# Splitting each layer's projection weights in six parts, spread over two bodies and two engines

## The chip, the cores and the metric

The program runs on one core of a Trainium2 chip, as one launch. The metric is the device time of the program in microseconds (us). Before the change the median of three runs is 2226.67 us (2226.47 to 2230.18).

## What is computed

The input is a batch of 8 sequences of 256 tokens with 128 channels. First comes one global attention block with 16 heads of 8 channels (the first 17% or so of the time; the change does not touch it). Then come six layers, each a windowed attention and a gated feed-forward network, over the same 8 sequences:

```python
def attn_layer(x, Wqkv, qs, ksc, Wo):
    q, k, v = jnp.split(x @ Wqkv, 3, -1)          # Wqkv: 128 x 3072
    q = l2norm(q) * qs
    k = l2norm(k) * ksc
    q = q * cos * scale + rotate_half(q) * sin * scale
    k = k * cos * inv + rotate_half(k) * sin * inv
    return local_attention(q, k, v) @ Wo          # 16 heads of 64, windows of 32
...
for i in range(6):
    x = attn_layer(shift_tokens(x), Wqkv[i], q_scale[i], k_scale[i], Wo[i]) + x
    x = ffn_layer(shift_tokens(x), ln_g[i], ln_b[i], W1[i], b1[i], W2[i], b2[i]) + x
```

All of it is fp32. The kernel multiplies with Wqkv in three products of a shorter fp32 type, fp32r: the weight w is split into a high part wh (w rounded to fp32r) and a low part wl = w - wh, and likewise x into xh and xl; the product is xh*wh + xh*wl + xl*wh.

## The kernel before, in words

`build_layers` (from L641) writes one instruction stream for each engine by hand. The unit of work is a *body*: one step of a software pipeline over 6 layers x 8 sequences = 48 indices n, plus three steps to drain it. Body n does four things at once (the letters are those of the code): F, the projections of sequence n; A, normalisation, scores and weighted values of n-1; C, output projection and mean of n-2; E, the feed-forward network of n-3. Eight bodies make a layer; body 0 of a layer is its first, body 7 its last (B = 8). There are loops in hardware (`Fori`), and the engines meet by semaphores alone.

The projections of a body are eight units of 512 columns for 128 tokens (`raw`, L1216 to L1228; three matmuls each). `UNITS` takes the column blocks in the order q first half, k first half, q second half, k second half, two units (one for each half of the tokens) for each block. Four more such products make the values (`values`, L1230 to L1240): j = 0 and 1 at the end of body n, j = 2 and 3 at the start of body n+1. The products of a unit go to one of two PSUM banks, so that `raw` number u waits until ScalarE has squared and VectorE has rotated unit u-2 (in `need(pe, squared, ...)` and `need(pe, turned, ...)`).

VectorE (DVE) in a body, in this order: `rotate(0)` (L1059), `add_attention` (L1099), `norm_x` (L1109, L1110), `sum_squares(0)` (L1063), `rotate(1)`, a gate, `rotate(2)`, a gate, `center(0)` (L1084, L1085), a gate, `center(1)`, `rotate(3)`, `rotate(4)`, `sum_squares(2)`, `add_ffn`, `deviate`, `take_o(0)` (L1093, L1094), `center(2)`, `take_o(1)`, `center(3)`, `rotate(5)`, `take_o(2)`, `rotate(6)`, `rotate(7)`, `take_o(3)`, two `sum_squares`, and `roots` (the reciprocal roots, L97 to L102). TensorE (PE) ends a body with `transpose_probs(2)`, `raw(6)`, `weigh_values(2)`, `transpose_probs(3)`, `raw(7)`, `weigh_values(3)`, `values(0)`, `variances`, `values(1)`, and starts the next with `values(2)` and `(3)`, the transposes of the attention output, half of the output projection, `raw(0)`, `raw(1)`, the other half, two transposes and a small product, `raw(2)`, then `hidden(0)`, which waits for `norm_x`. `raw(0)` waits for GpSimd (POOL), whose `prepare` (L822 to L825) splits x. After that POOL scales the last body's q and k by the roots (`apply_norms`, L845) and adds the rotated halves (`add_turned`, L836, L837).

The weights of a layer (128 x 3072, 1.5 MB) are loaded into `stage` once for each layer by a DMA of SyncE. That DMA waits for `w_low` of the layer in hand and is issued in body 1 of that layer, some 250 us before its data are used. In body 0 of a layer VectorE splits them, in three parts of 1024 columns, each a cast (L1037, the high part) and a subtraction (L1039, the low part). Part 0 and `scale_rotation` (L1041 to L1048: two products of 256 columns that put the layer's q and k scales into the rotation tables) stand ahead of `rotate(0)`; parts 1 and 2 stand between `sum_squares(0)` and `rotate(1)`. TensorE waits for part 0 at `raw(0)`, for part 1 at `raw(2)` and for part 2 at `values(0)`:

```python
def split(l, t):
    need_apart(dve, *((raw_ready, l * B * NUN) if t < 2 else (v_ready, l * B * NV)))
    at = slice(INNER * t, INNER * t + INNER)
    nc.vector.tensor_copy(wh[:, at], stage[:, at]).then_inc(w_high, 1)
    dve.wait_ge(w_high, l * WPARTS + t + 1)
    nc.vector.tensor_tensor(wl[:, at], stage[:, at], wh[:, at].bitcast(F32), ALU.subtract).then_inc(w_low, 1)
```

VectorE's layer loop holds two copies of the body (body 0 with the splits, and one that runs seven times); the loops of the other engines hold one.

Of the kernel before, what the change touches and what calls it, by code (L numbers as in the profile page):

```python
# [18 lines left out]
ALU = mybir.AluOpType  # L19
# [621 lines left out]
def build_layers(nc, x1, X, idf, idb, stage, w_loaded, w_qkv, qk_scale, w_o, ffn_par, w_1, w_2, rot, w_mask, out):  # L641
# [6 lines left out]
    with ctx:  # L648
# [70 lines left out]
        CONSTS, FFN_PARTS, WPARTS, VMOVES = 3, 3, 3, 3  # L719
# [15 lines left out]
        def layers_begun(n):  # L735
            return (n + B - 1) // B

# [142 lines left out]
        def _(act):  # L880
# [68 lines left out]
            def step(n, b, F, A, C, E):  # L949
                a, t, r = n - 1, n - 2, n - 3  # L950
                bt = (b + B - 2) % B
# [48 lines left out]
                if A:  # L1000
                    copy_pT(a, 1)
                    probs(a, 2)
# [14 lines left out]
            walk(act, top, step)  # L1017
# [7 lines left out]
        def _(dve):  # L1025
# [7 lines left out]
            def split(l, t):  # L1033

                need_apart(dve, *((raw_ready, l * B * NUN) if t < 2 else (v_ready, l * B * NV)))
                at = slice(INNER * t, INNER * t + INNER)
                nc.vector.tensor_copy(wh[:, at], stage[:, at]).then_inc(w_high, 1)  # L1037
                dve.wait_ge(w_high, l * WPARTS + t + 1)
                nc.vector.tensor_tensor(wl[:, at], stage[:, at], wh[:, at].bitcast(F32), ALU.subtract).then_inc(w_low, 1)  # L1039

            def scale_rotation(l):  # L1041
                dve.wait_ge(const_in, 16 * CONSTS)
                for k in range(2):
                    last = nc.vector.tensor_tensor(
                        rots[:, k, :, :, :].rearrange("p i c d -> p (i c) d"), rotb[:, k, :, :, :].rearrange("p i c d -> p (i c) d"),
                        qks[:, bass.ds(l, 1), k, :].to_broadcast([P, 2 * TT, HD]), ALU.mult)
                last.then_inc(rot_ready, 1)
                dve.wait_ge(wmask_ready, 1)  # L1048
                wait_apart(dve, cleared, rot_ready, l + 1)
# [72 lines left out]
            def step(n, b, F, A, C, E, first=None):  # L1122
# [18 lines left out]
                if first is not None:  # L1141
                    split(first, 1)
                    split(first, 2)
# [22 lines left out]
                if A:  # L1166
# [3 lines left out]
                    center(a, 3)  # L1170
                if F:
# [17 lines left out]
            step(0, 0, True, False, False, False, first=0)  # L1189
            step(1, 1, True, True, False, False)  # L1190
            step(2, 2, True, True, True, False)
            with dve.Fori(3, B) as b:
                step(b, b, True, True, True, True)
            with dve.Fori(1, DEPTH) as l:
                step(l * B, 0, True, True, True, True, first=l)
                with dve.Fori(1, B) as b:
                    step(l * B + b, b, True, True, True, True)
            step(LAST, 0, False, True, True, True)
            step(LAST + 1, 1, False, False, True, True)
            step(LAST + 2, 2, False, False, False, True)  # L1200
# [9 lines left out]
        def _(pe):  # L1210
# [5 lines left out]
            def raw(n, l, u):  # L1216
# [3 lines left out]
                if u in (0, 2):  # L1220
# [326 lines left out]
```

## Time and profile before

| | us |
|---|---|
| median of three runs | 2226.67 |
| the profiled execution's own time | 2218.38 |
| span of its trace | 2216.7 |
| TensorE matmul busy | 1950.6 (88%) |
| VectorE busy | 1793.8 (81%) |
| ScalarE busy | 1307.3 (59%) |
| GpSimd busy | 1072.7 (48%) |
| mean granted TensorE clock, share of full | 0.94 |

The layers fill the trace from 365 us to the end. An ordinary body takes 35.3 us. The time is the span plus less than 2 us around it. In timelines a line is one instruction, or several alike; in square brackets stands how long its engine was idle before it, and who released it. [...]

### The profile page before, as it was taken

The numbers are of one execution on the slowest core, as the hardware profiler recorded it, in microseconds if no ns is written. First come the engines' busy times: TensorE is split into PE (matmuls) and PEld (weight loads), VectorE is DVE, ScalarE is ACT, GpSimd is POOL, SyncE is SP. The second block draws the span as 40 slices with busy tenths as digits, with TensorE's granted clock in tenths as the row PEclk, the third lists the DMA queues.
The fourth block names the chain that finished last, engine by engine and source line by source line (L and its number), as shares of the span: only waits on it lengthen the run. The fifth ranks groups of instructions, "written<-read, shape, count | busy, mean of one in ns | idle before, by whom it ended". The sixth has DMA issues, their size and how long they took to land. (4 is left out here: it accounts for less than half of the span.)

```text
span 2216.7 us, 84129 instructions
## 1 busy us (share of the span) xinstructions
PE 1950.6 (88%) x33353; PEld 1557.0 (70%) x33353; DVE 1793.8 (81%) x3277; ACT 1307.3 (59%) x2449; POOL 1072.7 (48%) x1387
## 2 busy tenths in 40 slices
PE   4888842889989999989999899998999998999993
PEld 3555531577877888868888688787788886888872
DVE  6898866778887888888888788888888888888864
ACT  3677641456656566646666556665656664656651
POOL 3000001656565566556556556556556655656630
PEclk8788785999999999999999999999999999999997
DMA  1000001201002011002011011010201100101100
GB/s 64 13 25 22 30 33 37 62 22 30 21 25 65 28 34 29 21 17 71 28 34 34 17 55 44 20 31 17 71 28 34 32 18 17 43 28 34 34 18 19
DMA packets 27854, 72.20 MB, mean 33 GB/s; under 512 B 7139, under 2 KB 12686, under 8 KB 27022
## 3 DMA queue, kind: packets, MB, share of 16 engines
q1 hardware_dynamic: 25726, 70.29, 10.5%
q10 hardware_dynamic: 2064, 1.05, 0.2%
q8 instruction: 40, 0.66, 0.1%
q14 instruction: 24, 0.20, 0.0%
HBM read 21.22 MB, written 5.37 MB: 12 GB/s over the span
## 5 line engine op out<-in xcount | busy, mean ns | idle before, releaser
L1059 DVE TENSOR_TENSOR cs<-rawb,rots 128x1024 f32<-128x1024 f32 x384 | 464.0, 1219 | 119.8 <-ACT sq L888 116.1
L836 POOL TENSOR_TENSOR part<-cs 128x256 f32<-128x256 f32 x384 | 280.7, 731 | 548.4 <-DVE cs L1059 532.8
L845 POOL TENSOR_TENSOR part<-part,nrm 128x512 f32<-128x512 f32 x384 | 401.5, 1071 | 68.4 <-DVE nrm L102 68.4
L888 ACT ACTIVATE sq<-rawb 128x512 f32<-128x512 f32 x384 | 229.0, 596 | 235.4 <-PE rawb L1228 229.1
L837 POOL TENSOR_TENSOR part<-cs 128x256 f32<-128x256 f32 x384 | 280.7, 731 | 0.0
L1226 PE MATMUL rawb<-wh,xh 128*128 128x512 f32 x384 | 190.2, 495 | 92.1 <-DVE wl L1039 52.0
L909 ACT ACTIVATE pr<-pr 128x512 f32<-128x512 f32 x192 | 121.2, 631 | 190.3 <-DVE pr L1085 190.3
L1250 PE MATMUL wide<-idf,part 128*128 128x128 f32 x1536 | 228.4, 277 | 5.6 <-POOL part L845 4.9
L1063 DVE TENSOR_REDUCE nrm<-sq 128x16 f32<-128x1024 f32 x192 | 228.1, 1208 | 0.0
L1284 PEld LDWEIGHTS wide<-V,pT 64*32 64x32 f32 x12288 | 187.5, 106 | 56.6 <-issue 56.6
L1284 PE MATMUL wide<-V,pT 64*32 64x65 f32 x12288 | 215.5, 218 | 9.6 <-issue 4.8
L1264 PEld LDWEIGHTS scb<-kT,qT 64*32 64x32 f32 x12288 | 180.0, 107 | 59.8 <-issue 59.8
L1264 PE MATMUL scb<-kT,qT 64*32 64x64 f32 x12288 | 211.3, 218 | 2.5 <-issue 2.5
L1250 PEld LDWEIGHTS wide<-idf,part 128*128 128x128 f32 x1536 | 183.6, 142 | 34.7 <-POOL part L845 8.6
L1084 DVE TENSOR_REDUCE mx<-scb 128x8 f32<-128x512 f32 x192 | 132.8, 692 | 78.7 <-PE scb L1264 78.5
L1305 PE MATMUL tb<-OT,wo 128*128 128x256 f32 x768 | 185.6, 386 | 0.0
L904 ACT ACTIVATE V<-scb 128x512 f32<-128x512 f32 x192 | 114.9, 599 | 95.1 <-PE scb L1240 95.0
L1226 PEld LDWEIGHTS rawb<-wh,xh 128*128 128x128 f32 x384 | 74.5, 194 | 122.7 <-issue 100.9
L1305 PEld LDWEIGHTS tb<-OT,wo 128*128 128x128 f32 x768 | 145.7, 195 | 20.9
L1228 PE MATMUL rawb<-wh,xl 128*128 128x512 f32 x384 | 156.1, 406 | 0.0
L1227 PE MATMUL rawb<-wl,xh 128*128 128x512 f32 x384 | 155.7, 405 | 0.0
L914 ACT ACTIVATE pT<-scb 128x512 f32<-128x512 f32 x192 | 115.1, 600 | 59.0 <-PE scb L1271 59.0
(208 smaller groups left out, 4046.3 us busy)
## 6 DMA issues: line engine op xcount, KB each, us to landing
V<-V SPq DMA_DIRECT2D x96, 390.0 KB, 4.0
stage<-w_qkv_dram SPq DMA_DIRECT2D x6, 1536.0 KB, 8.7
V<-V SPq DMA_DIRECT2D x48, 130.0 KB, 3.5
scratch<-g_osb SPq DMA_DIRECT2D x8, 512.0 KB, 2.6
wo<-w_o_dram SPq DMA_DIRECT2D x6, 512.0 KB, 9.1
w<-w_dram SPq DMA_DIRECT2D x6, 384.0 KB, 3.1
w<-w_dram SPq DMA_DIRECT2D x6, 192.0 KB, 2.9
g_oc<-scratch SPq DMA_DIRECT2D x32, 32.0 KB
```

The costliest lines, as they stand in the source:

```text
L836: nc.gpsimd.tensor_tensor(dst[:, :, 0, :], c[:, :, 0, :], s[:, :, 1, :], ALU.add)
L837: nc.gpsimd.tensor_tensor(dst[:, :, 1, :], c[:, :, 1, :], s[:, :, 0, :], ALU.add).then_inc(added, 1)
L845: nc.gpsimd.tensor_tensor(p3, p3, nrm[:, 2, UH * u:UH * u + UH].unsqueeze(2).to_broadcast([P, UH, HD]), ALU.mult).then_inc(scaled, 1)
L888: nc.scalar.activation(sq[:, u % RING, :], rawb[:, u % 2, :], ACT.Square).then_inc(squared, 1)
L1059: nc.vector.tensor_tensor(dst, src, tab, ALU.mult).then_inc(turned, 1)
L1063: nc.vector.tensor_reduce(nrm[:, 0, UH * u:UH * u + 2 * UH], sq[:, u % RING:u % RING + 2, :].rearrange("p k (h d) -> p (k h) d", d=HD), AX ...
L1226: mm(ps, x_hi, wh[:, cols], start=True, stop=False)
L1228: mm(ps, x_lo, wh[:, cols], start=False, stop=True).then_inc(raw_ready, 1)
L1250: last = nc.tensor.transpose(wide[:, u % 2, P * c:P * c + P], part[:, u, P * c:P * c + P], idf[:])
L1264: last = mm(scb[m0:m0 + WIN, g % 2, KW * at:KW * at + KW], qT[r0:r0 + HD, c, WIN * u:WIN * u + WIN], kT[r0:r0 + HD, c, WIN * u:WIN * u + K ...
L1284: last = mm(wide[q0:q0 + WIN, u // 4, VW * h:VW * h + VW], pT[k0:k0 + KW, g % 2, at // 2, WIN * h:WIN * h + WIN], V[k0:k0 + KW, at // 2, G ...
L1305: last = mm(tb[:, 1, 0:T], wo[:, c, :], OT[:, c, :], start=c == 0, stop=c == QC - 1)
```

## The change

The weights are split in six parts of 512 columns, in the order in which the units use them (`PARTS`). The high parts are made by ScalarE (`split_high`), the low parts by VectorE (`split_low`). Parts 0 to 2 of a layer are made in the last body of the layer before it, parts 3 to 5 in its own body 0. VectorE does three subtractions in each of these bodies, between `center(3)` and `rotate(5)`. ScalarE does part 3 ahead of `probs(0)` (L909), and parts 4 and 5, and the next layer's 0 to 2, between `copy_pT(1)` (L914) and `probs(2)`. For the first layer all six parts of both kinds stand ahead of its first body. `scale_rotation` stays where it is, and the semaphore `rot_ready` now counts each of its two products. TensorE waits for `w_low` at `raw` 0, 2, 4 and 6 and at `values` 0 and 2 (before: `raw` 0 and 2 and `values` 0). ScalarE and VectorE get a walk of their own (`walk_layers`), whose layer loop holds three copies of the body (0, 1 to 6, 7), with the first and the last layer written out outside it.

```diff
-        CONSTS, FFN_PARTS, WPARTS, VMOVES = 3, 3, 3, 3
+        CONSTS, FFN_PARTS, WPARTS, VMOVES = 3, 3, 6, 3
+
+        PARTS = (0, 2, 1, 3, 4, 5)
...
+        def walk_layers(eng, step):
+
+            step(0, 0, True, False, False, False, first=0)
+            step(1, 1, True, True, False, False)
+            step(2, 2, True, True, True, False)
+            with eng.Fori(3, B - 1) as b:
+                step(b, b, True, True, True, True)
+            step(B - 1, B - 1, True, True, True, True, following=1)
+            with eng.Fori(1, DEPTH - 1) as l:
+                step(l * B, 0, True, True, True, True, first=l)
+                with eng.Fori(1, B - 1) as b:
+                    step(l * B + b, b, True, True, True, True)
+                step(l * B + B - 1, B - 1, True, True, True, True, following=l + 1)
+            step(LAST - B, 0, True, True, True, True, first=DEPTH - 1)
+            with eng.Fori(1, B) as b:
+                step(LAST - B + b, b, True, True, True, True)
...
+            def split_high(l, k):
+
+                if k == 0:
+                    act.wait_ge(w_loaded, 16 * (l + 1))
+                if not isinstance(l, int) or l > 0:
+                    if k < 4:
+                        act.wait_ge(raw_ready, l * B * NUN - NUN + 2 * k + 2)
+                    else:
+                        act.wait_ge(v_ready, l * B * NV - NV + 2 * (k - 4) + 2)
+                at = slice(UW * PARTS[k], UW * PARTS[k] + UW)
+                nc.scalar.activation(wh[:, at], stage[:, at], ACT.Copy).then_inc(w_high, 1)
...
+                if isinstance(first, int) and first == 0:
+                    for k in range(WPARTS):
+                        split_high(0, k)
...
                 if C:
                     align(t, bt)
+                if later:
+                    split_high(first, 3)
                 if A:
                     probs(a, 0)
...
                 if A:
                     copy_pT(a, 1)
+                if later:
+                    split_high(first, 4)
+                    split_high(first, 5)
+                if following is not None:
+                    for k in range(3):
+                        split_high(following, k)
+                if A:
                     probs(a, 2)
...
-            def split(l, t):
...
+            def split_low(l, k):
+                at = slice(UW * PARTS[k], UW * PARTS[k] + UW)
+                dve.wait_ge(w_high, l * WPARTS + k + 1)
                 nc.vector.tensor_tensor(wl[:, at], stage[:, at], wh[:, at].bitcast(F32), ALU.subtract).then_inc(w_low, 1)
...
                 if first is not None:
-                    dve.wait_ge(w_loaded, 16 * (first + 1))
-                    split(first, 0)
-                    scale_rotation(first)
+                    scale_rotation(first, 0)
+                    scale_rotation(first, 1)
...
-                if first is not None:
-                    split(first, 1)
-                    split(first, 2)
...
                     center(a, 3)
+                if later:
+                    for k in range(3, WPARTS):
+                        split_low(first, k)
+                if following is not None:
+                    for k in range(3):
+                        split_low(following, k)
                 if F:
                     rotate(n, 5)
...
-                if u in (0, 2):
+                if u % 2 == 0:
                     pe.wait_ge(w_low, WPARTS * l + 1 + u // 2)
...
                 if j == 0:
-                    pe.wait_ge(w_low, WPARTS * l + 3)
+                    pe.wait_ge(w_low, WPARTS * l + 5)
+                if j == 2:
+                    pe.wait_ge(w_low, WPARTS * layer_of(n) + 6)
```

## Rows read from the trace of the kernel before

**Rows 1.** Stretches: start:end, length, PE, PEld, DVE, ACT, POOL busy, PEclk, DMA, GB/s.

```profile
618.60:653.90 35.30, 33.61 (x657) 27.65 (x655) 30.06 (x49) 23.00 (x42) 21.57 (x28) 1.00 0.09 26
```

**Rows 2.** The same view of the second body 0; the sum over all five.

```profile
950.70:998.60 47.90, 38.93 (x663) 31.90 (x664) 39.16 (x58) 23.08 (x42) 23.39 (x28) 0.89 0.07 19
...
sum 242.00, PE 196.70 PEld 161.05 DVE 196.22 ACT 115.70 POOL 116.95; mean PE 39.34 PEld 32.21 DVE 39.24 ACT 23.14 POOL 23.39
```

**Rows 3.** Timeline of PE in that body 0: `raw(0)` and `raw(2)`.

```profile
954.89 0.77 PE L1226 MATMUL rawb<-wh,xh 128*128 128x512 f32 x1 [5.50 <-DVE wl L1039]
...
965.56 0.57 PE L1226 MATMUL rawb<-wh,xh 128*128 128x512 f32 x1 [4.08 <-DVE wl L1039]
```

**Rows 4.** Timeline of PE in an ordinary body 1: `raw` 0, 2, 6 and 7.

```profile
702.67 0.47 PE L1226 MATMUL rawb<-wh,xh 128*128 128x512 f32 x1 [0.69 <-POOL xl L825]
...
707.10 0.48 PE L1226 MATMUL rawb<-wh,xh 128*128 128x512 f32 x1
...
725.94 0.48 PE L1226 MATMUL rawb<-wh,xh 128*128 128x512 f32 x1
...
728.38 0.48 PE L1226 MATMUL rawb<-wh,xh 128*128 128x512 f32 x1
```

**Rows 5.** Timeline of DVE in the second body 0.

```profile
951.79 0.88 DVE L1037 CAST wh<-stage 128x1024 fp32r<-128x1024 f32 x1 [0.96 <-DVE nrm L102]
952.70 1.95 DVE L1039 TENSOR_TENSOR wl<-stage,wh 128x1024 fp32r<-128x1024 f32 x1
954.57 2.44 DVE L1044 TENSOR_TENSOR rots<-rotb,qks 128x256 f32<-128x256 f32 x2
957.35 1.23 DVE L1059 TENSOR_TENSOR cs<-rawb,rots 128x1024 f32<-128x1024 f32 x1 [0.34 <-ACT sq L888]
...
964.09 1.23 DVE L1039 TENSOR_TENSOR wl<-stage,wh 128x1024 fp32r<-128x1024 f32 x1
```

**Rows 6.** Timeline of DVE in body 1: `rotate(0)`, `add_attention`, `norm_x`; `center(3)`, `rotate(5)`.

```profile
704.44 1.22 DVE L1059 TENSOR_TENSOR cs<-rawb,rots 128x1024 f32<-128x1024 f32 x1 [1.10 <-ACT sq L888]
706.27 0.42 DVE L1099 TENSOR_TENSOR X<-X,tb 128x256 f32 x1 [0.60 <-PE tb L1305]
706.95 0.42 DVE L1109 TENSOR_TENSOR t<-dev,tb 128x256 f32<-128x256 f32 x1 [0.26 <-PE tb L1326]
...
726.38 0.69 DVE L1085 TENSOR_TENSOR pr<-scb,mx 128x512 f32<-128x512 f32 x1
726.99 1.22 DVE L1059 TENSOR_TENSOR cs<-rawb,rots 128x1024 f32<-128x1024 f32 x1
```

**Rows 7.** Timeline of ACT in body 1: `probs(2)`.

```profile
724.85 0.63 ACT L909 ACTIVATE pr<-pr 128x512 f32<-128x512 f32 x1 [3.27 <-DVE pr L1085]
```

**Rows 8.** Timeline of POOL in body 1: the addition that follows `rotate(5)`.

```profile
728.28 0.73 POOL L836 TENSOR_TENSOR part<-cs 128x256 f32<-128x256 f32 x1 [6.74 <-DVE cs L1059]
```

**Rows 9.** Timeline of PE in the first layer, after a short idle.

```profile
400.61 0.50 PE L1226 MATMUL rawb<-wh,xh 128*128 128x512 f32 x1 [2.77 <-POOL xl L825]
```

**Rows 10.** Timeline of ACT as the layers begin: its last copy of the block before.

```profile
364.40 0.60 ACT L387 ACTIVATE X<-g_addb 128x512 f32<-128x512 f32 x1 [0.26 <-PE g_addb L521]
```

**Rows 11.** Timeline of DVE in the first layer's body 0.

```profile
371.30 1.17 DVE L1044 TENSOR_TENSOR rots<-rotb,qks 128x256 f32<-128x256 f32 x2 [2.33 <-DMA part<-w_mask_dram]
...
379.61 0.93 DVE L1037 CAST wh<-stage 128x1024 fp32r<-128x1024 f32 x1
...
383.58 2.35 DVE L1059 TENSOR_TENSOR cs<-rawb,rots 128x1024 f32<-128x1024 f32 x2
```

**Rows 12.** PE's sequencer: semaphore waits of L729; nanoseconds min, median, max.

```profile
L729 PEldq EVENT_SEMAPHORE  x384: 51/51/51, 378.6 to 2122.4; - x192
```

**Rows 13.** Timeline of PE in the first body 0 of a loop.

```profile
688.18 0.31 PE L1284 MATMUL wide<-V,pT 64*32 64x65 f32 x6 [1.00 <-issue]
```

**Rows 14.** DMA from 760 to 2150 us: an instruction queue, and a move of V.

```profile
q14 instruction: 2, 0.02, 0.0%
...
V<-V SPq DMA_DIRECT2D x38, 130.0 KB, 3.5
```

More of the change, by code:

```diff
@@ L736, in layers_begun, with layer_of @@
             return (n + B - 1) // B
+        def layer_of(n):
+            return n // B
+        def walk_layers(eng, step):
[13 more added lines that the diff above has]
+                step(LAST - B + b, b, True, True, True, True)
+            step(LAST, 0, False, True, True, True)
+            step(LAST + 1, 1, False, False, True, True)
+            step(LAST + 2, 2, False, False, False, True)
         def walk(eng, top, step):
@@ L947, in gelu, with step @@
                 nc.scalar.activation(gl[:, j % 2, :], tb[:, j % 2, 0:T], ACT.Gelu, bias=fpar[:, 3 + FC + j:4 + FC + j]).then_inc(gelu_ready, 1)
-            def step(n, b, F, A, C, E):
+            def step(n, b, F, A, C, E, first=None, following=None):
                 a, t, r = n - 1, n - 2, n - 3
+                if isinstance(first, int) and first == 0:
+                    for k in range(WPARTS):
+                        split_high(0, k)
+                later = first is not None and not (isinstance(first, int) and first == 0)
                 bt = (b + B - 2) % B
@@ L1015, in step @@
                     copy_values(n, 1)
-            walk(act, top, step)
+            walk_layers(act, step)
             act.wait_ge(fdev_ready, 1)
@@ L1031, in _, with scale_rotation @@
             step_a, step_e = Steps(dve, a_step), Steps(dve, e_step)
-            def split(l, t):
[L1035 to L1038, printed above, removed]
-                nc.vector.tensor_tensor(wl[:, at], stage[:, at], wh[:, at].bitcast(F32), ALU.subtract).then_inc(w_low, 1)
[L1041 to L1049, printed above, removed]
+            def split_low(l, k):
+                at = slice(UW * PARTS[k], UW * PARTS[k] + UW)
+                dve.wait_ge(w_high, l * WPARTS + k + 1)
+                nc.vector.tensor_tensor(wl[:, at], stage[:, at], wh[:, at].bitcast(F32), ALU.subtract).then_inc(w_low, 1)
+            def scale_rotation(l, k):
+                if k == 0:
+                    dve.wait_ge(const_in, 16 * CONSTS)
+                nc.vector.tensor_tensor(
+                    rots[:, k, :, :, :].rearrange("p i c d -> p (i c) d"), rotb[:, k, :, :, :].rearrange("p i c d -> p (i c) d"),
+                    qks[:, bass.ds(l, 1), k, :].to_broadcast([P, 2 * TT, HD]), ALU.mult).then_inc(rot_ready, 1)
+                if k == 0:
+                    dve.wait_ge(wmask_ready, 1)
+                wait_apart(dve, cleared, rot_ready, 2 * l + k + 1)
             def rotate(n, u):
@@ L1120, in add_ffn, with step @@
                                                ALU.add, ALU.add).then_inc(x_updated, 1)
-            def step(n, b, F, A, C, E, first=None):
+            def step(n, b, F, A, C, E, first=None, following=None):
+                later = first is not None and not (isinstance(first, int) and first == 0)
+                if isinstance(first, int) and first == 0:
+                    for k in range(WPARTS):
+                        split_low(0, k)
                 a, t, r = n - 1, n - 2, n - 3
@@ L1188, in _ @@
             dve.wait_ge(cleared, 1)
[L1189 to L1200, printed above, removed]
+            walk_layers(dve, step)
             step_v.body((LAST + 2) * V_BODY)
```

## The prediction

> **What bounds the kernel now.** I first compared whole bodies. In an ordinary body TensorE (PE) is busy for 33.6 of 35.3 us at the full clock [rows 1]: PE sets the pace, and its queue has almost no slack. The five body 0 of the layers 1 to 5 take 242.0 us together, 48.4 each, with the same PE work [rows 2]. Five ordinary bodies would take 5 x 35.3 = 176.5, so the splits cost 65.5 us there. The mean granted clock of such a body is 0.89 [rows 2].
>
> The timeline of PE in such a body says where it goes: `raw(0)` waits 5.50 us and `raw(2)` 4.08 us, both for the low part on VectorE [rows 3]; in an ordinary body `raw(0)` waits 0.69 and `raw(2)` not at all [rows 4]. That is 5.50 - 0.69 + 4.08 = 8.9 of the mean 13.1 us. [...] The timeline of VectorE shows what it does meanwhile: after 0.96 us of idle the cast 0.88, the subtraction 1.95, two products for the rotation tables 2.44, and a further 0.34 before `rotate(0)` [rows 5].
>
> **The change part by part.**
>
> *Splits out of the head of body 0.* Both waits of PE for VectorE go. With them goes the idle time that took the clock down. Removed: 65.5 us in five bodies. One microsecond of it stays: in the first of them PE stands still for 1.00 us in the middle of `weigh_values(1)`, for nothing the profile names [rows 13]; the layer loop runs there for the first time, and PE's stream stays about as it is. I take 64.5.
>
> *What stays at the head.* `scale_rotation` is still ahead of `rotate(0)`. Ordinarily VectorE is idle 1.10 us before `rotate(0)` [rows 6]. Now it waits 0.96, takes 2.44 for the two products and 0.34 more [rows 5], 3.74 in all: `rotate(0)` is 2.6 us late. `add_attention` and `norm_x` follow it, with 0.60 and 0.26 us of idle of their own [rows 6]; so x is normalised 1.8 us late, and `hidden(0)`, and all of PE behind it, 1.8 us late. `raw(2)` is held up by the same `rotate(0)`, inside that. Bounds: the two products took only 1.17 us at the start of the layers [rows 11], where POOL does not work beside them, which would leave 0.5; if nothing is absorbed, 2.6. In body 0 POOL runs `apply_norms` beside them as before, hence 1.8.
>
> *Subtractions in the tail, in two bodies.* A 512-column subtraction is not in the trace. The nearest rows: 0.69 us for the subtraction of `center(3)` on 512 columns, with 0.61 to the next start [rows 6], and 1.23 for a `split` subtraction of 1024 [rows 5]. I take 0.64 each, 1.9 for three. Upper end: the 1.95 of the one beside POOL against 1.23 [rows 5] makes 1.1 each, 3.3 for three; but POOL is idle for 6.74 us up to the end of `rotate(5)` [rows 8], and stays so, since it waits for just that. `rotate(5)` starts without idle ahead of it [rows 6], so VectorE has no slack there. `raw(7)` needs `rotate(5)`, which ends at 726.99 + 1.22 = 728.21 [rows 6], and starts at 728.38 [rows 4]: PE has none either. So in the last body of a layer PE is 1.9 us late at `raw(7)`. In body 0 `raw(6)` meets a wait first: it started at 725.94 [rows 4], and part 3 is there only after `center(3)` and one subtraction, at about 726.99 + 0.7, so 1.8 late; `raw(7)` then is 1.9 late, and the one delay lies within the other. Two bodies, 3.8 us; behind it `weigh_values(3)` and the roots move by the same, and no more. Lower end zero, if PE had slack that the rows do not show.
>
> *Copies on ScalarE.* Three stand ahead of `probs(2)`, where ScalarE is idle for 3.27 us [rows 7]. The nearest row to a 512-column copy is 0.60 [rows 10], 1.8 for three: hidden, with 1.4 to spare, and ready before VectorE's 726.99. Without that cover they would delay the exponentials by 1.8 in each of ten bodies. The single one ahead of `probs(0)` in body 0 could push a later square by some tenths; I count nothing.
>
> *Sum for one border between layers*: 1.8 + 1.9 + 1.9 = 5.6, for five 28.0.
>
> *The first layer.* All splits now stand ahead of its body 0. ScalarE is free from 365.0 [rows 10]. VectorE used to be idle for 2.33 us before the tables at 371.30, waiting for a DMA [rows 11]. Its old cast and subtraction ahead of them took some 0.88 and 1.23 [rows 5], so 2.1 + 2.33 = 4.4 us are free, and six subtractions need 3.8. Nothing is late. What leaves is the block between 379.61 and 383.58 on VectorE [rows 11]: 4.0 us. PE was waiting for it. Bounds: 2 to 4.
>
> *The new waits of TensorE*: three more in each body. `raw(2)` carries the old one and starts with no idle, like `raw(6)` and `raw(7)`, which do not [rows 4]: zero. Upper end: a wait of the sequencer takes 51 ns [rows 12], 3 x 48 x 0.051 = 7.3 us.
>
> *The clock*: idle of 1.9 us before `raw(7)` is new. After 2.77 us of idle the first matmul took 0.50 us, the full level [rows 9]. So zero; if it fell, some 0.3 us on each of about ten matmuls (0.77 against 0.47, [rows 3, 4]), 3 us in ten bodies, 30 in all.
>
> *SyncE, the stage DMA, POOL*: the load of the next weights waited for `w_low` and is now released later in body 0; but it stands behind the move of V of that same body, which ends in body 1. Nothing moves.
>
> *More code.* The layer loops of VectorE and ScalarE now hold three bodies instead of two and one, with more bodies written out. A first pass can stall as on PE: 1.0 us [rows 13], counted once.
>
> Sum: 64.5 - 28.0 + 4.0 - 1.0 = 39.5 us. The profiled execution would go from 2218.4 to 2178.9. The median of the runs was 8.3 us above that execution, 0.4%; from the median, 2226.7 - 39.5 = 2187.2, which I give.
>
> **The rivals.**
>
> *The longer loops are loaded again at every layer (15%).* From 760 to 2150 us the instruction queue that the trace shows beside PE's moved two packets [rows 14], so the loops of before ran from what was already there. By the program text VectorE's new layer loop has some 345 instructions with its waits and register work, where the old one had some 235. If the jump back to its head then waits for a transfer, the nearest row is the smaller move of V, 3.5 us from issue to landing [rows 14]. It stands ahead of the table products, where no slack is left: 4 x 3.5 = 14 us, time 2201. What speaks against it is that VectorE was idle just 0.96 us at its head with two bodies [rows 5], which tells nothing of three. [...]
>
> *The tail costs more (12%)*: the subtractions at 1.1 us, `scale_rotation` unabsorbed at 2.6: (2 x 3.3 + 2.6) x 5 = 46, time 2205. Against it stands POOL's idle time [rows 8].
>
> *PE absorbs the tail (8%)*: only the head and some of the tail remain, 2 to 3 us a border: time about 2173. For it speaks that a busy share of 33.6 in 35.3 leaves room [rows 1]; against it that the idle seen is in front of `raw(0)` and rides along.
>
> *Nothing is won (4%)*: the two tails and the head together cost what the splits did, 13.1 a border. It takes a fall of the clock in both bodies (2 x 3 us) besides the dearer tail (9.2): time 2222. Against it: [rows 9].
>
> *Slower (3%)*: the engines' code is fetched anew at every body, in the loops of VectorE or ScalarE, so that each of 48 bodies starts late. The break-even is 39.5 / 48 = 0.8 us a body; at the 1.00 us of [rows 13] it costs 48, time 2235. Against it: the inner loops are no longer than before, and ran without transfers [rows 14].
>
> **How the numbers follow.** My forecast has 58%: 2180 to 2196 on its own. The range goes from 2175, where a third of the tail is absorbed and the head costs 0.5, to 2207, which takes in the loading rival and the dearer tail. Outside are the last two rivals and most of the absorbed case. About 0.2%, 4.5 us, is what a measurement of this kernel can tell from no change: faster 0.93, the same 0.04, slower 0.03.
>
> **What would show it.** In the profile of the changed kernel: body 0 takes some 39 us and the last body of a layer 37.2; `raw(0)` waits for POOL with 0.7 us and never for VectorE; the clock stays at 1.00 across borders; L1039's successor takes 0.69; ScalarE's wait at `probs(2)` shrinks from 3.27 to about 1.5; `raw(7)` has about 1.8 us of idle, released by `rotate(5)`. I am wrong if VectorE's idle ahead of the tables grows beyond 2 us (loading), if ordinary bodies leave 35.3, or if matmuls at 0.77 us remain at the borders.

## The result, and the profile after

Four runs of the changed kernel gave a median of 2199.43 us (2192.93 to 2210.22), against 2226.57 for four runs of the kernel before beside them (2223.93 to 2230.18): a ratio of 0.988 (95%: 0.984 to 0.992), 27 us less. The forecast was 2187.2, a gain of 39.5; the range of 2175 to 2207 holds the result. The profiled execution took 2192.93 us with a span of 2191.1, against 2218.38 and 2216.7 before.

From the page of the kernel after: the engines' busy times, then the two queues that load instructions.

```profile
PE 1945.5 (89%) x33353; PEld 1549.4 (71%) x33353; DVE 1771.2 (81%) x3277; ACT 1329.4 (61%) x2485; POOL 1065.2 (49%) x1387
...
q8 instruction: 40, 0.66, 0.1%
q14 instruction: 45, 0.37, 0.1%
```

VectorE lost 23 us of work and ScalarE gained 22, while PE's share hardly moved. The last line has the first hint: between 760 and 2150 us, q14 moved two packets before [rows 14]. Now there are more, as is shown below.

Bodies are measured here from the start of `roots` to the start of the next `roots`. The stretches of the kernel after, in this order: an ordinary body, the last body of layer 1, body 0 of the layers 1, 2, 3, 4 and 5 (columns as in [rows 1]; the third from the end, PEclk, is the granted TensorE clock as a share of full).

```profile
825.40:860.80 35.40, 34.70 (x662) 28.63 (x661) 29.86 (x50) 23.05 (x43) 21.51 (x28) 1.00 0.09 26
...
896.16:933.39 37.23, 35.04 (x662) 28.69 (x661) 31.61 (x53) 24.73 (x46) 21.54 (x28) 1.00 0.09 25
...
644.86:684.03 39.17, 35.23 (x661) 28.48 (x660) 33.67 (x54) 24.60 (x46) 22.03 (x28) 1.00 0.09 26
933.39:977.50 44.11, 37.49 (x661) 30.28 (x660) 32.87 (x54) 24.84 (x46) 21.69 (x28) 0.92 0.08 22
1226.85:1271.04 44.19, 37.52 (x661) 30.29 (x660) 32.88 (x54) 24.82 (x46) 21.68 (x28) 0.92 0.08 22
1520.42:1564.83 44.41, 37.30 (x661) 30.05 (x660) 32.87 (x54) 24.78 (x46) 21.69 (x28) 0.92 0.08 22
1814.20:1853.71 39.51, 35.23 (x661) 28.35 (x660) 34.54 (x54) 24.44 (x46) 22.01 (x28) 1.00 0.08 24
```

The ordinary body is what it was, and the last body has its forecast 37.2. Body 0 comes in two kinds. In the layers 1 and 5 it takes 39.2 and 39.5, near the forecast (39.0). In the layers 2, 3 and 4 it takes 44.2, with a granted clock of 0.92. Just these three are entered by the jump back to the head of the hardware loop over the layers; layer 1 is its first pass, and layer 5 is written out behind it.

The timeline of VectorE, the kernel after: the head of body 0 in layer 1, then in layer 2, and the tail of that body.

```profile
649.88 0.80 DVE L1091 TENSOR_TENSOR rots<-rotb,qks 128x256 f32<-128x256 f32 x1 [0.77 <-DVE nrm L102]
650.91 0.96 DVE L1091 TENSOR_TENSOR rots<-rotb,qks 128x256 f32<-128x256 f32 x1 [0.23 <-DVE rots L1091]
652.17 1.22 DVE L1106 TENSOR_TENSOR cs<-rawb,rots 128x1024 f32<-128x1024 f32 x1 [0.31 <-DVE rots L1091]
...
942.96 0.43 DVE L1091 TENSOR_TENSOR rots<-rotb,qks 128x256 f32<-128x256 f32 x1 [5.32 <-issue]
...
944.33 1.22 DVE L1106 TENSOR_TENSOR cs<-rawb,rots 128x1024 f32<-128x1024 f32 x1 [0.30 <-DVE rots L1091]
...
968.22 1.89 DVE L1086 TENSOR_TENSOR wl<-stage,wh 128x512 fp32r<-128x512 f32 x3
```

Layer 1 reads as forecast. In layer 2 VectorE stands still for 5.32 us ahead of the first table product, for nothing that the profile names but "issue". The last line is the tail: three subtractions in 1.89 us.

The timeline of PE at the same places: `raw(0)`, `raw(2)` and the wait for normalised x in layer 1; `raw(7)` in the last body of that layer; `raw(0)`, `raw(2)` and `raw(6)` in body 0 of layer 2.

```profile
648.38 0.47 PE L1268 MATMUL rawb<-wh,xh 128*128 128x512 f32 x1 [0.72 <-POOL xl L850]
...
653.54 0.47 PE L1268 MATMUL rawb<-wh,xh 128*128 128x512 f32 x1 [0.48 <-DVE cs L1106]
...
655.07 0.67 PE L1382 MATMUL tb<-xn,w 128*128 128x256 f32 x2 [0.58 <-DVE xn L1157]
...
927.31 0.47 PE L1268 MATMUL rawb<-wh,xh 128*128 128x512 f32 x1 [1.53 <-DVE cs L1106]
...
936.90 0.47 PE L1268 MATMUL rawb<-wh,xh 128*128 128x512 f32 x1 [0.70 <-POOL xl L850]
...
945.70 0.77 PE L1268 MATMUL rawb<-wh,xh 128*128 128x512 f32 x1 [4.13 <-DVE cs L1106]
...
969.14 0.47 PE L1268 MATMUL rawb<-wh,xh 128*128 128x512 f32 x1 [1.72 <-DVE wl L1086]
```

`raw(0)` waits only for POOL now, 0.7 us (before 5.50 [rows 3]). Where VectorE stalls, `raw(2)` waits 4.13 us for `rotate(0)` and starts at 0.77 us, where the `raw(2)` of layer 1 took 0.47. The two idle stretches of 1.53 and 1.72 us at the tail left the clock where it was (0.47).

The waits of VectorE over the layers add the stalls up: engine, line, releaser, then total, count, longest.

```profile
DVE rots L1091 <- issue: 16.5, 3, 5.8
```

Three stalls, 16.5 us. In the DMA view, q14 has 18 packets, 0.15 MB in all, between 760 and 1850 us, and three of them fall around this stall: one in each of the stretches 937.5 to 940, 940 to 943 and 943 to 946 us. A packet is 0.37 MB / 45, some 8 KB.

**The account.** I compare the stretch from the first `roots` of the layers to that of body 47, because the block ahead of the layers varies from run to run (those first `roots` began at 392 to 420 us in the profiles of this study). It took 1730.5 us before and 1709.0 after, 21.5 less. By bodies: the five body 0 were 49.6, 47.9, 48.8, 47.3 and 48.6 (242.1) and are 211.4, which saves 30.7; the last bodies of five layers cost 2.7 for layer 0 (38.10 against 35.37) and 4 x 1.88 = 7.5; body 3 of layer 0 saves 1.5. Sum 22.0. Outside that stretch, the first body of layer 0 saves 4.3, the block ahead of it 1.3, and the drain of the pipeline (from the `roots` of body 47 to the end) costs 1.6. Together, from the measured 21.5, 25.5, the difference of the two profiled executions.

### The profile page after: what moved, and what is told of

It is laid out like the page before. It is cut to its first block and busy times, and to the rows that moved or that the text cites. A ratio compares the mean times of both kernels' runs of the same rounds, so it can differ in the third digit from the quotient of the medians.

```text
span 2191.1 us, 84107 instructions
## 1 busy us (share of the span) xinstructions
PE 1945.5 (89%) x33353; PEld 1549.4 (71%) x33353; DVE 1771.2 (81%) x3277; ACT 1329.4 (61%) x2485; POOL 1065.2 (49%) x1387
## 5 line engine op out<-in xcount | busy, mean ns | idle before, releaser
L870 POOL TENSOR_TENSOR part<-part,nrm 128x512 f32<-128x512 f32 x384 | 393.5, 1051 | 68.6 <-DVE nrm L102 68.6
L1349 PE MATMUL tb<-OT,wo 128*128 128x256 f32 x768 | 181.2, 379 | 0.0
```

The costliest lines, as they stand in the source:

```text
L870: nc.gpsimd.tensor_tensor(p3, p3, nrm[:, 2, UH * u:UH * u + UH].unsqueeze(2).to_broadcast([P, UH, HD]), ALU.mult).then_inc(scaled, 1)
L1349: last = mm(tb[:, 1, 0:T], wo[:, c, :], OT[:, c, :], start=c == 0, stop=c == QC - 1)
```

## The experiments

Two theories stood for the missing 12 us. **The jump back of VectorE:** its layer loop of three bodies does not stay loaded, and three jumps fetch it anew. **Another cause at that border:** ScalarE's loop, which grew too, or a wait of the step that the profile doesn't name. A further question was what the tails are worth. "Stretch" below is always the one from the first `roots` to those of body 47; the changed kernel has 1709.0.

### The layer loop written out, for VectorE alone and for ScalarE alone

```diff
-            with eng.Fori(1, DEPTH - 1) as l:
-                step(l * B, 0, True, True, True, True, first=l)
-                with eng.Fori(1, B - 1) as b:
-                    step(l * B + b, b, True, True, True, True)
-                step(l * B + B - 1, B - 1, True, True, True, True, following=l + 1)
+            for l in range(1, DEPTH - 1):
+                step(l * B, 0, True, True, True, True, first=l)
+                with eng.Fori(1, B - 1) as b:
+                    step(b + l * B, b, True, True, True, True)
+                step(l * B + B - 1, B - 1, True, True, True, True, following=l + 1)
```

Only the loop over four layers becomes straight code; the loop over six bodies within each layer stays. For VectorE:

> VectorE's layer loop written out for the layers 1 to 4 (the inner loop of six bodies stays), nothing else changed. Theory A (the jump back to the head of a long loop waits for its code): the bodies 0 of layers 2 to 4 fall from 44.1 to 44.4 us to the 39.2 to 39.5 of layers 1 and 5, VectorE's 5.3 us idle before the first table product is gone, the time falls by 3 x 4.9 = 14.7 us to about 2185. Theory B (the 5 us come from the table products or their waits, whatever the code's place): bodies 0 stay at 44, no gain. Theory C (all new code stalls at first use): 2 to 5 us more in each layer, slower.

For ScalarE, with VectorE left in its loop:

> ScalarE's layer loop written out instead of VectorE's. Theory A: the stall is VectorE's own, bodies 0 of layers 2 to 4 stay at 44 us, time as the changed kernel's, about 2199. If ScalarE's reload is what holds the border up (it also loads code there), they fall by some us.

With VectorE written out: 2186.53 us (2181.14 to 2191.09), ratio 0.981 (0.976 to 0.987), stretch 1689.5. The five body 0 take 40.28, 37.52, 37.54, 37.54 and 39.94; in the first and the last of them the clock fell for a short time, which the next section takes up. Its stretches: the last body of layer 1, body 0 of layer 2, body 0 of layer 5.

```profile
904.47:941.70 37.23, 34.23 (x658) 28.69 (x661) 31.69 (x52) 24.69 (x46) 21.58 (x28) 1.00 0.09 25
...
941.70:979.23 37.53, 34.01 (x657) 28.42 (x660) 33.30 (x55) 24.58 (x46) 21.92 (x28) 1.00 0.09 25
...
1802.41:1842.35 39.94, 35.72 (x657) 29.67 (x660) 33.53 (x54) 24.46 (x46) 21.98 (x28) 0.96 0.08 24
```

No wait of VectorE ahead of the tables is put down to issue any more, and the last body keeps its 37.23. The theory that new straight code stalls at its first use falls with it: VectorE's code of the layers 2 to 4 runs once each, q14 moves two packets for each of these layers (6 from 930 to 1810 us), and nothing waits. With ScalarE written out: one run, 2205.26 us; the stall is where it was. Its last bodies take 38.14 to 38.16 in every layer, 0.9 more than in the loop, and its stretch is 1717.8, 8.8 longer. The first line below is the waits of VectorE in that kernel, the second its body 0 of layer 2.

```profile
DVE rots L1098 <- issue: 16.3, 3, 5.5
```

```profile
944.28:988.75 44.47, 36.70 (x657) 29.97 (x660) 32.92 (x55) 24.44 (x46) 21.73 (x28) 0.92 0.08 22
```

So the stall hangs on VectorE's stream alone. ScalarE's loop loads nothing at that border, other than the expectation has it: in the two padded kernels without a stall (next section), where ScalarE keeps its loop, q14 moves no packet from 930 to 1810 us. Written out, the middle layers are even better than an undisturbed body 0 of the changed kernel, 37.53 against 39.2. Its timeline shows the two table products as one line without a gap, each 0.80 us, where the loop had 0.80 and 0.96 with 0.23 and 0.31 between (above).

```profile
946.05 1.61 DVE L1098 TENSOR_TENSOR rots<-rotb,qks 128x256 f32<-128x256 f32 x2
```

In the loop these operands' addresses hang on the layer number in a register; written out they are constants. No run separates that from the other effects of writing the loop out.

### The same loop, moved in memory

Packets of 8 KB moved around the stall (above). If the stall is a wait for them, its length may change with the place at which the loop begins. Extra waits on a semaphore that has long been reached stand ahead of the first body, so that all code behind them is shifted. Where one wait stood, 49, 97 and 193 stand now. On that line the traces have 24, 48 and 96 instructions (EVENT_SEMAPHORE, 50 ns each on the median) and none in the kernel without them; so these are what was added.

```diff
-            dve.wait_ge(cleared, 1)
+            for _ in range(49):
+                dve.wait_ge(cleared, 1)
             walk_layers(dve, step)
```

> [...]

> [...] Theory B (tables or waits are at fault) and a theory by the loop's length alone (338 is over what is held): 44 us stays, time 2200.

> [...] A theory by which any padding helps: 38.6 to 40.0 us as with 24 and 48.

By theory A, with blocks of code counted from the start of the program, I expected body 0 at 44 us and the stall with 24 added, 39.3 us, no stall and a time of some 2185 with 48, and 44 us and the stall again with 96; by theory B 44 us with 24 and with 48.

| instructions added | us | stretch | body 0 of layers 1 to 5 | stall | q14 packets, 930 to 1810 us |
|---|---|---|---|---|---|
| 0 | 2199.43 | 1709.0 | 39.2, 44.1, 44.2, 44.4, 39.5 | 5.3 to 5.8 us, three times | 15 |
| 24 | 2190.91 (one run) | 1695.6 | 40.9, 38.6, 40.0, 38.6, 39.5 | none | 0 |
| 48 | 2192.02 | 1698.8 | 41.0, 38.6, 40.0, 39.8, 40.9 | none | 0 |
| 96 | 2219.28 (one run) | 1707.4 | 39.2, 44.0, 43.6, 42.3, 39.5 | 3.3 us on the mean, three times | 16 |

The 2219.28 of the last is not the price of the stall: its layers began late, at 420 us. With 48 the ratio to the kernel before is 0.983 (0.977 to 0.988). The last column is from the DMA view of that stretch of time, which takes in all three jumps: with 24 and 48 added it has no line for q14, with 0 and 96 added it has these:

```profile
q14 instruction: 15, 0.12, 0.0%
```

```profile
q14 instruction: 16, 0.13, 0.0%
```

The waits of VectorE ahead of the tables, with 48 added and then with 96:

```profile
DVE rots L1091 <- DVE nrm L102: 2.7, 5, 0.7
```

```profile
DVE rots L1091 <- issue: 9.8, 3, 3.5
```

The unstalled bodies differ too, by 1.4 us and more, and these runs show why: the clock. PE with 24 added, `raw(6)` and `raw(7)` in body 0 of layer 2 (38.60 us), then in body 0 of layer 3 (40.04 us):

```profile
976.38 0.47 PE L1269 MATMUL rawb<-wh,xh 128*128 128x512 f32 x1 [1.72 <-DVE wl L1086]
...
978.70 0.48 PE L1269 MATMUL rawb<-wh,xh 128*128 128x512 f32 x1
```

```profile
1264.36 0.47 PE L1269 MATMUL rawb<-wh,xh 128*128 128x512 f32 x1 [1.72 <-DVE wl L1086]
...
1267.88 0.78 PE L1269 MATMUL rawb<-wh,xh 128*128 128x512 f32 x1
```

The waits are the same to a hundredth, and the first matmul behind them is at the full level in both. In layer 3 the clock falls just after it (0.96 over the body, against 1.00), and the body is 1.4 longer. So the idle time of 1.7 us that this change puts ahead of `raw(6)` can cost the clock. It does so in two of the five body 0 with 24 added, in four with 48, in two with VectorE written out (the 40.28 and the 39.94), and in the changed kernel in none. With 48 four falls of 1.4 us make some 5.6 of the 7 us by which it came out above the expected 2185.

### ScalarE's part of the work given back to VectorE

On the kernel with VectorE written out, the high parts too are made by VectorE, each directly ahead of its subtraction.

```diff
-                    split_high(first, 3)
...
             def split_low(l, k):
+                if k == 0:
+                    dve.wait_ge(w_loaded, 16 * (l + 1))
...
+                nc.vector.tensor_copy(wh[:, at], stage[:, at]).then_inc(w_high, 1)
                 dve.wait_ge(w_high, l * WPARTS + k + 1)
```

> On e1 (VectorE's layer loop written out), the high parts are made by VectorE again, each ahead of its low part, in the same places in the tails. Theory: VectorE has no slack there, so each 512-column cast (half of the 0.68 us for 1024, and a wait for itself) adds 0.4 to 0.5 us, 1.2 to 1.5 in each of ten bodies: body 7 from 37.2 to 38.5, bodies 0 from 37.5 to 38.8, some 13 us slower than e1. Rival: the ScalarE copies bought nothing since PE waits for the place of the work alone: same as e1.

One run, 2206.53 us, 20 more than the median without the edit; stretch 1716.6, 27.1 more. The last bodies take 38.61 to 38.62 in the layers 1 to 4, as expected (1.4 more). Body 0 takes 42.8 to 43.1 in the layers 2 to 5, where 38.8 was expected. PE in this kernel: `raw(7)` in a last body, a matmul a little later, `raw(6)` in the body 0 that follows; then the stretches around the two.

```profile
939.47 0.47 PE L1282 MATMUL rawb<-wh,xh 128*128 128x512 f32 x1 [2.92 <-DVE cs L1120]
...
943.94 0.77 PE L1296 MATMUL scb<-wh,xh 128*128 128x512 f32 x1
...
978.65 0.76 PE L1282 MATMUL rawb<-wh,xh 128*128 128x512 f32 x1 [2.19 <-DVE wl L1100]
```

```profile
936.00:948.00 12.00, 9.08 (x93) 7.31 (x93) 11.52 (x25) 2.80 (x6) 4.21 (x6) 0.72 0.00 1
...
978.00:986.00 8.00, 7.33 (x147) 5.79 (x148) 7.41 (x12) 2.34 (x5) 3.16 (x5) 0.79 0.00 0
```

The casts are only 0.42 us each; but with them PE's idle stretches at the two tails grow from 1.5 and 1.7 us to 2.9 and 2.2, and in both places the clock falls here: the granted share is 0.72 and 0.79. It fell so in the last bodies of the layers 1 to 4 and in body 0 of the layers 2 to 4, but not in the last body of layer 0, after the same 2.92, nor in body 0 of the layers 1 and 5. In the last body the first matmul behind the idle time still takes 0.47 and a later one 0.77; in body 0 the 0.76 is there at once. So ScalarE's share of this change is worth 27 us of the stretch: 14 if VectorE's time costs 1.4 in each of ten bodies, as in the last ones; the rest I put down to the clock, since PE is busy for 38.5 us in such a body 0 and for 34.0 without the edit. The expectation had the first and not the second.

### Subtractions spread over the body, and the tables moved

Is the tail the price of VectorE's work, or of its place? On the kernel with VectorE written out, the three subtractions stand apart: behind `rotate(3)`, behind `take_o(0)`, and behind `take_o(2)`.

```diff
                     rotate(n, 3)
+                spread(0)
+                if F:
                     rotate(n, 4)
...
                     take_o(a, 0)
+                spread(1)
...
-                if following is not None:
-                    for k in range(3):
-                        split_low(following, k)
...
                     take_o(a, 2)
+                spread(2)
```

> On e1, the three subtractions of a tail go to places where VectorE's queue has idle time or TensorE does not wait for it: one between rotate(3) and rotate(4) (0.85 us idle there), one between take_o(0) and center(2) (0.42 idle), one behind take_o(2). The next layer's first high part moves ahead of square(4). Theory: the 1.9 us a tail is the queueing of three subtractions ahead of rotate(5) and nothing else, so body 7 falls from 37.2 to about 35.6 and bodies 0 from 37.5 to about 35.9, 10 x 1.6 = 16 us off e1, some 2170. Rival: VectorE is full over the body, the work only moves: 37.2 stays.

2167.56 us (2166.23 to 2172.10), ratio 0.976 (0.973 to 0.980); stretch 1679.9, 9.6 less where 16 was expected. The last bodies take 36.62 and body 0 36.97 in the middle layers. The three subtractions on VectorE, and `raw(7)` on PE:

```profile
916.92 0.68 DVE L1095 TENSOR_TENSOR wl<-stage,wh 128x512 fp32r<-128x512 f32 x1
...
921.93 0.68 DVE L1095 TENSOR_TENSOR wl<-stage,wh 128x512 fp32r<-128x512 f32 x1
...
928.07 1.22 DVE L1095 TENSOR_TENSOR wl<-stage,wh 128x512 fp32r<-128x512 f32 x1
```

```profile
927.50 0.48 PE L1282 MATMUL rawb<-wh,xh 128*128 128x512 f32 x1
```

`raw(7)` has no idle time left, so the first two subtractions are hidden. The third is not: it stands between `take_o(2)` and the roots and takes 1.22 us instead of 0.68, and the roots and the next body are late by it. An addition of POOL had begun 0.06 us before it (928.01, 0.73 us). The first subtraction met POOL too, but there VectorE began first, at 916.92, and POOL's addition at 917.08 took 1.12 instead of 0.73. At each border it is so: the one that begins second takes longer (VectorE's third subtraction 1.17 to 1.22 us, POOL's addition 1.11 to 1.12).

The next edit, on top of this, makes the tables in the last body, ahead of its roots:

```diff
-                if first is not None:
+                if first is not None and not later:
                     scale_rotation(first, 0)
...
                     sum_squares(n, 6)
+                if following is not None:
+                    scale_rotation(following, 0)
+                    scale_rotation(following, 1)
```

> e7 with the two table products at the end of body 7, between the last sum of squares and the roots, instead of at the head of body 0. Theory: what the head costs depends on where its code and POOL are; in the layers 2 to 4 it was only 0.3 us (37.54 against 37.23), so there no gain or 0.2 us loss; in the layers 1 and 5, if the products were what made their bodies 0 2.4 to 2.7 us longer, these fall to 36, 5 us in all. Rival: those two are longer for code used the first time by other engines, and stay.

2173.44 us (2171.49 to 2176.68), ratio 0.978 (0.975 to 0.982); stretch 1679.6. Last body and body 0:

```profile
907.62:945.19 37.57, 35.93 (x670) 30.06 (x673) 32.84 (x55) 25.76 (x48) 22.87 (x30) 1.00 0.09 25
945.19:980.73 35.54, 33.46 (x652) 27.51 (x655) 31.82 (x53) 23.61 (x44) 21.44 (x28) 1.00 0.09 26
```

Body 0 falls by 1.4 to almost an ordinary one, but the last body rises by 0.95. That leaves 0.5 a border, and the stretch as a whole, with bodies 1 to 3 of layer 0 some 2 us longer in this profile, shows no gain. In the layers 1 and 5 body 0 falls by 1.5, from 37.98 and 37.90 to 36.45 and 36.36; it stays 0.9 above the others, so the table products were not what made these two longer.

### The low parts by GpSimd

POOL is idle for 6.74 us at the tail [rows 8]. On the kernel with VectorE written out, it makes the low parts there, between two of its additions; VectorE keeps only the tables. Layer 0's low parts stay on VectorE.

```diff
+            def split_low(l, k):
+                at = slice(UW * PARTS[k], UW * PARTS[k] + UW)
+                pool.wait_ge(w_high, l * WPARTS + k + 1)
+                nc.gpsimd.tensor_tensor(wl[:, at], stage[:, at], wh[:, at].bitcast(F32), ALU.subtract).then_inc(w_low, 1)
...
                     add_turned(n, 4)
+                if first is not None and not (isinstance(first, int) and first == 0):
+                    for k in range(3, WPARTS):
+                        split_low(first, k)
+                if following is not None:
+                    for k in range(3):
+                        split_low(following, k)
+                if F:
                     add_turned(n, 5)
```

> On e1, the low parts of the layers 1 to 5 are made by GpSimd, between add_turned(4) and add_turned(5), where it waits 6.7 us for VectorE; VectorE does only the tables. Theory: a 512-column subtraction takes GpSimd about 1.1 us (its L845 on 512 columns takes 1.05), three end before rotate(5) does, nothing is queued on VectorE, and both tails lose their 1.9 us: body 7 at 35.4, bodies 0 of the layers 2 to 4 at 35.7, some 18 us off e1. Rival 1: the three and what ScalarE needs before them do not fit, add_turned(5) is late and body 7 stays over 36. [...]

2162.54 us (2160.51 to 2168.57), ratio 0.972 (0.969 to 0.975); stretch 1670.4, 19.1 less than with VectorE's tails (18 expected). Stretches: last body of layer 1, body 0 of layers 2 and 5; and the three subtractions on POOL's timeline.

```profile
899.43:934.75 35.32, 34.73 (x662) 28.58 (x661) 29.75 (x50) 24.52 (x46) 25.32 (x31) 1.00 0.10 27
934.75:970.46 35.71, 34.79 (x662) 28.53 (x661) 31.50 (x52) 24.61 (x46) 25.59 (x31) 1.00 0.09 26
1784.17:1821.71 37.54, 35.18 (x662) 28.46 (x661) 32.76 (x52) 24.43 (x46) 25.71 (x31) 1.00 0.09 25
```

```profile
922.48 3.74 POOL L883 TENSOR_TENSOR wl<-stage,wh 128x512 fp32r<-128x512 f32 x3 [0.62 <-ACT wh L981]
```

1.25 us each, twice VectorE's, but in idle time: POOL's next addition still waits 2.4 us for `rotate(5)`. The last body is ordinary again, and body 0 costs 0.4.

With VectorE relieved, is the written-out stream still needed? The last edit puts VectorE back into the loops of the kernel before, a layer loop of two bodies (223 instructions):

```diff
-            walk_layers(dve, step, written_out=True)
+            with dve.Fori(3, B) as b:
+                step(b, b, True, True, True, True)
+            with dve.Fori(1, DEPTH) as l:
+                step(l * B, 0, True, True, True, True, first=l)
+                with dve.Fori(1, B) as b:
+                    step(l * B + b, b, True, True, True, True)
```

> [...] Theory A: no reload, no idle before the tables beyond 1 us; bodies 0 0.5 to 2 us longer than e9's, since the tables are again addressed by a register and meet GpSimd (39.2 against 37.5 is what that made in the layers 1 and 2 of the changed kernel and e1), up to 8 us over e9. Theory B (unrolling itself was the gain): 5 us of idle come back.

2163.92 us (2157.51 to 2182.84), ratio 0.971 (0.967 to 0.974); stretch 1675.2. VectorE ahead of the tables, and body 0 of layer 2:

```profile
DVE rots L1107 <- DVE nrm L102: 4.1, 5, 0.9
```

```profile
954.78:991.52 36.74, 35.01 (x662) 28.54 (x661) 31.63 (x51) 24.60 (x46) 25.76 (x31) 1.00 0.09 25
```

No stall by issue. Body 0 takes 1.0 more than in the middle layers of the written-out kernel: VectorE is idle 0.9 us at the loop's head, as before the change (0.96 [rows 5]). The two versions can't be told apart by their times; both are faster than the kernel before and the changed one.

## Why the prediction was right, and where it was not

The range held the result, but the forecast's own 2180 to 2196 did not, and two of the three signs that it named for being wrong came: VectorE's idle time ahead of the tables grew beyond 2 us, and matmuls at 0.77 us remained at the borders. Most terms were right; the one on code was not.

**The bound**, right: with the splits gone from the head, PE sets the pace again, and undisturbed body 0 take 39.2 and 39.5 where 39.0 followed from the sum. The microsecond kept for PE's first pass in layer 1 was 0.4.

**Splits out of the head**, right where VectorE did not stall: `raw(0)` waits 0.7 for POOL and takes 0.47, where it took 0.77 behind 5.50 us of idle [rows 3]. The clock stayed at 1.00 there, and fell to 0.92 in the three others.

**The head**, 1.8 forecast, about right, with its steps a little off. From the end of the roots to `rotate(0)` VectorE takes 0.77 + 0.80 + 0.23 + 0.96 + 0.31 = 3.07 us, against 1.10 in an ordinary body [rows 6]: 2.0 late, not 2.6. (The 1.17 us of the two products at the start of the layers was not without POOL, as the prediction has it: its cast of 0.79 us began at 371.40, 0.10 behind them.) PE then waits twice, 0.48 at `raw(2)` and 0.58 at the normalised x. Beyond an ordinary body and the tail, body 0 of layer 1 takes 1.9, and the middle ones of 38.6 take 1.4. That layer 5 is as near is in part chance: its code is written out, without the gaps at the tables, and PE waits there for ScalarE (0.7) instead.

**The tail**, right in size and place: 3 subtractions 1.89 us (1.9), the last body 1.88 longer (1.9), idle 1.53 ahead of `raw(7)` and 1.72 ahead of `raw(6)` (1.8 to 1.9). The rival of a dearer tail and that of a tail absorbed by PE both fall.

**ScalarE's copies**, right. The timeline of ScalarE in the last body of layer 1, after:

```profile
918.62 1.66 ACT L965 ACTIVATE wh<-stage 128x512 fp32r<-128x512 f32 x3
922.00 0.63 ACT L934 ACTIVATE pr<-pr 128x512 f32<-128x512 f32 x1 [1.72 <-DVE pr L1132]
```

Three copies take 1.66 us, and 1.72 of the idle time ahead of `probs(2)` is left (1.4 to 1.5 forecast). What they are worth was seen by giving them back: 27 us of the stretch.

**The first layer**, right. The timeline of VectorE there, after: the six subtractions, and the rotations between which the old splits stood.

```profile
365.71 3.70 DVE L1086 TENSOR_TENSOR wl<-stage,wh 128x512 fp32r<-128x512 f32 x6 [6.38 <-POOL xl L834]
...
377.98 2.57 DVE L1106 TENSOR_TENSOR cs<-rawb,rots 128x1024 f32<-128x1024 f32 x2
```

Six take 3.70 us (3.8 forecast); from the first splitting instruction to the first `roots` it is 26.75 us against 31.05 before, 4.3 less (4.0). **The new waits of TensorE**, right: an ordinary body is 35.3 to 35.4 us still. **The clock at the tails**, right for this kernel (no fall after up to 1.7 us of idle), but by a reading that could not carry it, and with luck. The prediction took zero from the first matmul behind an idle time [rows 9]. With 24 added the first one after 1.72 us is at the full level as well, and `raw(7)` behind it is not. The same idle time did bring the fall in two of five body 0 there, at 1.4 us where two equal bodies can be compared, about half of the 3 us that the text set for a fall. With high parts on VectorE, 2.2 and 2.9 us brought it in most borders.

**"A first pass can stall as on PE: 1.0 us, counted once"** is the step that failed. Written-out code of ScalarE costs 0.9 in the last body of layer 0: with ScalarE written out each last body has it, with VectorE written out only that of layer 0. Above all, the code is not kept: at each of three jumps back VectorE stands still for 5.3 to 5.8 us and the body is 44.24 - 39.3 = 4.9 us longer, 14.7 in all. That is the rival of the loops loaded again, which I gave 15%: "4 x 3.5 = 14, time 2201". Its mechanism, place and time are what happened (2199.4), though it was three jumps, not four, each dearer: not one transfer of 3.5 us but two or more packets in turn, and the clock's fall behind it. Against it stood only the 0.96 us at the old head, and that did say nothing of three bodies. The drain's 1.6 us stand in no term; PE is busy there for 49.6 us at a granted 0.82, where it was 48.0 at 0.84. One sum among the rivals is wrong: two falls of 3 us and the dearer tail of 9.2 make 15.2 a border, more than the 13.1 of "nothing is won", and a time of 2235, not 2222.

39.5 - 14.7 = 24.8; the account above has 25.5 for the profiled executions and the medians 27. By the 38.6 of unstalled bodies of the middle layers at the full clock (24 and 48 added) the stalls cost more, 5.6 each, 17 in all, and the other terms came out some 3 us better than forecast. That is within the spread of the runs.

## What to carry to other kernels

Count the instructions of a hardware loop when you split its body into cases, and look whether packets of code move while it runs. The old VectorE loop of two bodies ran without a packet of q14 from 930 to 1810 us and the new one of three moved 15, and 14.7 us of a 39.5 us gain went there; straight code over the outer loop, with the inner loop kept, gave it back, and its body 0 was also 1.8 us shorter in each middle layer. Before moving work to another place on a full engine, look for the engine that is idle at that very place: three subtractions cost 1.9 us a body on VectorE and nothing on POOL, though POOL needs twice as long for each.

## What the runs showed of the hardware that was not expected

- Whether a loop of 338 instructions on VectorE stays loaded depends on where it begins: 0 and 96 instructions of padding stall by 5.5 and 3.3 us on the mean at each jump back, 24 and 48 do not and move no packet of code there. The loads come as packets of 8 KB, one after the other.
- The same product of 128 x 256 took 0.80 and 0.96 us, with gaps of 0.23 and 0.31, when addressed by a register in a loop, and 0.80 without a gap when written out. In the kernel after, behind the stall, when POOL's scaling of q and k was over, it took 0.43.
- Idle time of PE did not act on the clock by its length alone: with 24 added it fell behind 1.72 us of idle in one body 0 and stayed behind the same 1.72 us in another; with high parts on VectorE it fell behind 2.92 us in four last bodies and not in that of layer 0. The first matmul behind the idle time can still be at the full level (0.47) where the clock falls just after it, so the later ones have to be read too.
- A 128 x 512 subtraction took 0.68 us on VectorE with POOL idle, and 1.25 on POOL. Where the two met, the one that began first kept its time and the other grew: VectorE's subtraction from 0.68 to 1.22, or POOL's addition from 0.73 to 1.12.
